# Three mask buffers and GpSimd additions in the last triple, eleven chunks of V ahead of quantisation, and the second normalisation ahead of the extrema

## The edit

- The number of V chunks done before the quantisation goes from 8 to 11, each waiting only for the load it needs; the loop over 18 chunks has V in its first 12 rounds and none in its last 6, and the V half that stood behind the loop is gone.
- Of half 1, VectorE counts three loads (0, 4, 5) and ScalarE three (1, 2, 3), where it was two and four. The first of them gives the shift before the first group normalisation. The second group normalisation stands behind one pair of extrema, where it stood behind four. The half-precision identity is cast by ScalarE, where it was VectorE. GpSimd does its bias work after the second normalisation.
- In the last triple the three masks have a spread buffer and a PSUM bank each. SyncE loads x again for these three members, and GpSimd adds it (`tensor_tensor`, 128x768) in place of the adding DMA; the last two weight parts come behind these additions.
- The statistics of the first 21 members are aggregated while the last three are underway, and put in as one tuple with the last three.

```diff
-VLEAD = CHUNKS - PAIRS - 1
+VLEAD = 11
+VPAIRS = CHUNKS - 1 - VLEAD
-ACT_LOADS = (1, 2, 3, 4)
+DVE_LOADS = (0, 4, 5)
+ACT_LOADS = (1, 2, 3)
...
+            for j in range(MEMBERS):
+                sp.wait_ge(s_query, 3 * (MEMBERS * (TRIPLES - 1) + j + 1))
+                sp.dma_start(x_last[:, j], x.rearrange("(a p) n -> p a n", p=P)[:, :, member(TRIPLES - 1, j)]
+                             ).then_inc(s_xlast[j], 16)
...
             pool.wait_ge(s_bias, 16 * 4)
+            pool.wait_ge(s_norm, 2)
...
             triple(TRIPLES - 1, tables=False)
+            for j in range(MEMBERS):
+                pool.wait_ge(s_xlast[j], 16)
+                pool.wait_ge(s_gain, 3 * (TRIPLES - 1) + j + 1)
+                v = value[:, :, member(TRIPLES - 1, j)]
+                pool.tensor_tensor(v, v, x_last[:, j], ALU.add).then_inc(s_x1_last, 1)
             weight_lo(NK - 1, 4)
             weight_lo(NK - 1, 5)
-            triple(TRIPLES, tables=False, units=False)
...
-            alternating(act, levels, 1, PAIRS)
-            v_copy(CHUNKS - 2, 0)
-            v_copy(CHUNKS - 2, 1)
+            alternating(act, levels, 1, VPAIRS + 1)
+            alternating(act, lambda c, slot, j: levels(c, slot, j, copy=False), VPAIRS + 1, PAIRS)
...
-            triple(TRIPLES, query=False)
-            spread(TRIPLES - 1, MEMBERS - 1)
+            spread(TRIPLES - 2, MEMBERS - 1)
+            act.wait_ge(s_query, 9 * TRIPLES)
+            for j in range(MEMBERS):
+                spread(TRIPLES - 1, j, last_rep[j], last=True)
...
-            alternating(pe, transposes, 0, PAIRS - 1)
-            transposes(CHUNKS - 2, 0, PAIRS - 1)
-            transposes(CHUNKS - 1, 1, PAIRS - 1, v=False)
+            alternating(pe, transposes, 0, VPAIRS)
+            alternating(pe, lambda c, slot, j: transposes(c, slot, j, v=False), VPAIRS, PAIRS)
...
-            v_half(CHUNKS - 2, 1)
...
             for j in range(MEMBERS):
-                mask_transposes(TRIPLES - 1, j)
+                mask_transposes(TRIPLES - 1, j, last_rep[j], last_mask_ps[j], last=True)
...
+            step(load_stats(1, DVE_LOADS[0], 0, 0, 1))
+            dve.tensor_scalar(shift[:, :], stats[:, 1, 0, 1:2], -1.0, None, ALU.mult).then_inc(s_shift, 1)
+            dve.wait_ge(s_shift, 1)
             group_norm(0, 0, 0, 1)
-            step(load_stats(1, 0, 0))
-            dve.tensor_scalar(shift[:, :], stats[:, 1, 0, 1:2], -1.0, None, ALU.mult).then_inc(s_shift, 1)
-            dve.tensor_copy(ident_h[:, :], ident).then_inc(s_ident, 1)
-            dve.wait_ge(s_shift, 1)
-            with dve.Fori(0, EXT_FIRST) as c:
-                extrema_of(0, c)
-            step(load_stats(1, LOADS - 1, LOADW // CHUNK))
+            load_stats(1, DVE_LOADS[0], 0, 1)
+            extrema_of(0, 0)
+            for k, i in enumerate(DVE_LOADS[1:]):
+                ins = load_stats(1, i, (k + 1) * (LOADW // CHUNK))
+            step(ins)
             act_stats()
-            group_norm(0, 1, 1, 2, 2 * (LOADW // CHUNK) + len(ACT_LOADS) // 2)
-            with dve.Fori(EXT_FIRST, LOADS) as c:
+            group_norm(0, 1, 1, 2, act_at + len(ACT_LOADS))
+            with dve.Fori(1, LOADS) as c:
                 extrema_of(0, c)
...
-            triple(TRIPLES, query=False)
-            x1_stats(TRIPLES - 1, 1)
-            x1_stats(TRIPLES - 1, 2)
+            x1_stats(TRIPLES - 2, 1)
+            for j in range(MEMBERS):
+                gain(TRIPLES - 1, j, last_mask_ps[j])
+            x1_stats(TRIPLES - 2, 2)
+
+            dve.wait_ge(s_stat2, 2 * (RCH - MEMBERS))
+            for a in range(HALVES):
+                ins = dve.bn_aggr(mv[:, a, :], stats[:, a, 0:RCH - MEMBERS].rearrange("p c s -> p (c s)"))
+            step(ins)
...
+            for j in range(MEMBERS):
+                x1_stats(TRIPLES - 1, j, last=True)
             dve.wait_ge(s_stat2, 2 * RCH)
-            group_norm(1, 2, 0, 2, RCH)
+            group_norm(1, 2, 0, 2, 2 * MEMBERS + 1, 2 * (RCH - MEMBERS) - 1)
```

More of the change, by code:

```diff
@@ L77 @@
 LOADW = PIX // LOADS
-EXT_FIRST = 4
-ACT_LOADS = (1, 2, 3, 4)
+DVE_LOADS = (0, 4, 5)
+ACT_LOADS = (1, 2, 3)
 EPS = 1e-5
@@ L220, in build @@
         mask_rep = scratch[:, 5120:5120 + RC].rearrange("p (d g k) -> p d g k", d=RT, k=MODS)
+        x_last = scratch[:, HALVES * RC:4 * HALVES * RC].rearrange("p (u a n) -> p u a n", u=MEMBERS, a=HALVES)
+        last_rep = [scratch[:, k * RC:(k + 1) * RC].rearrange("p (d g k) -> p d g k", d=RT, k=MODS) for k in range(2)]
+        last_rep.append(mask_rep)
         w_sum = scratch[:, 3072:3072 + 2 * C].rearrange("p (k o) -> p k o", k=2)
@@ L264, in build @@
         mask_ps = psum[:, 7, 0:RC]
+        last_mask_ps = [psum[:, 4 + j, 0:RC] for j in range(MEMBERS)]
         s_x = [[sem(f"x_in{a}_{i}") for i in range(LOADS)] for a in range(HALVES)]
@@ L292, in build @@
         s_x1 = [sem(f"x1_ready{j}") for j in range(MEMBERS)]
+        s_xlast = [sem(f"x_again{j}") for j in range(MEMBERS)]
+        s_x1_last = sem("x1_ready_last")
         s_raw = [sem("raw_in_first"), sem("raw_in_last")]
@@ L497, in v_copy @@
                                ACT.Identity, bias=bv_sb[:, m:m + 1]).then_inc(s_vout, 1)
+            act.wait_ge(s_cst, 16)
+            act.activation(ident_h[:, :], ident, ACT.Copy).then_inc(s_ident, 1)
             std(1, 0, 1)
@@ L552, in weights_hi, with spread @@
                         weight_hi(n, p)
-            def spread(i, j):
+            def spread(i, j, rep_=mask_rep, last=False):
+                before = 3 * i if last else 3 * i + j
                 act.wait_ge(s_col, i + 1)
-                if past(3 * i + j):
-                    act.wait_ge(s_mT, 3 * i + j)
+                if past(before) and (j == MEMBERS - 1 or not last):
+                    act.wait_ge(s_mT, before)
                 src = column_max.rearrange("p r (s d) -> p (r s) d", d=RT).rearrange(
                     "p (k j) (d g) -> p j d g k", j=MEMBERS, g=1)[:, j]
-                act.activation(mask_rep, src.broadcast_to([P, RT, P // MODS, MODS]), ACT.Copy).then_inc(s_rep, 1)
+                act.activation(rep_, src.broadcast_to([P, RT, P // MODS, MODS]), ACT.Copy).then_inc(s_rep, 1)
             def triple(i, query=True, before=True):
@@ L649, in transposes @@
             def transposes(c, slot, j, v=True):
-                if not past(c - 1):
+                if v and not past(c - 1):
                     v_half(j + VLEAD, slot)
@@ L696, in _ @@
             pe.wait_ge(s_xn[0], LOADS)
-            pe.wait_ge(s_xn[1], -(-VLEAD * CHUNK // LOADW))
-            with pe.Fori(LOADW // CHUNK, VLEAD) as c:
+            for c in range(LOADW // CHUNK, VLEAD):
+                pe.wait_ge(s_xn[1], c * CHUNK // LOADW + 1)
                 v_half(c, 0)
@@ L733, in query, with mask_transposes @@
                               ).then_inc(s_query, 1)
-            def mask_transposes(i, j):
+            def mask_transposes(i, j, rep_=mask_rep, out_=mask_ps, last=False):
                 pe.wait_ge(s_rep, 3 * i + j + 1)
-                if past(3 * i + j):
+                if not last and past(3 * i + j):
                     pe.wait_ge(s_gain, 3 * i + j)
                 for d in range(RT):
-                    last = pe.transpose(mask_ps[:, d * P:(d + 1) * P],
-                                        mask_rep[:, d].rearrange("p g k -> p (g k)"), ident)
-                last.then_inc(s_mT, 1)
+                    ins = pe.transpose(out_[:, d * P:(d + 1) * P],
+                                       rep_[:, d].rearrange("p g k -> p (g k)"), ident)
+                ins.then_inc(s_mT, 1)
             def triple(i, last=False, before=True):
@@ L807, in step, with group_norm @@
                 dve.wait_ge(dve_step, steps[0])
-            def group_norm(layer, n, lo, hi, parts=CHUNKS):
+            def group_norm(layer, n, lo, hi, tuples=2 * CHUNKS, skip=0):
                 w = hi - lo
@@ L812, in group_norm @@
                 for a in range(lo, hi):
-                    ins = dve.bn_aggr(mv[:, a, :], stats[:, a, 0:parts].rearrange("p c s -> p (c s)"))
+                    ins = dve.bn_aggr(mv[:, a, :], stats[:, a].rearrange("p c s -> p (c s)")[:, 3 * skip:3 * (skip + tuples)])
                 ins.then_inc(s_gin, 1)
@@ L834, in group_norm, with load_stats @@
                                          ALU.mult, ALU.mult).then_inc(s_norm, 1)
-            def load_stats(a, i, at):
+            def load_stats(a, i, at, lo=0, hi=LOADW // CHUNK):
                 dve.wait_ge(s_x[a][i], 16)
-                for j in range(LOADW // CHUNK):
+                for j in range(lo, hi):
                     ins = dve.bn_stats(stats[:, a, at + j],
@@ L844, in _ @@
             tuples = stats[:, 1].rearrange("p c (h s) -> p (c h) s", s=3)
-            act_at = 4 * (LOADW // CHUNK)
+            act_at = 2 * len(DVE_LOADS) * (LOADW // CHUNK)
             act_tuples = tuples[:, act_at:act_at + len(ACT_LOADS)]
@@ L951, in columns, with gain, x1_stats @@
```

(26 more changed lines are left out.)

## The computation

```python
x0 = x
n  = _gn(x)
# layer 0
a  = abs(n); q = floor(255 * (a - a.min()) / (a.max() - a.min()))     # per channel
f  = fftshift(fft2(q))
FQ = abs(ifft2(ifftshift(f * (1 in the middle 4 x 4 frequencies, 0 elsewhere))))
Q  = Wq @ FQ + bq                                                    # 256 x 9216
m  = Q.reshape(256 * 96, 96).max(axis=0)                              # 96 column maxima
V  = Wv @ n + bv
x1 = x0 + V * (1 + mask)                                             # mask spread from m
# layer 1
out = x1 + conv3x3(_gn(x1), weight_matrix)
```

## The kernel as it stood

| what | us |
|---|---|
| median of 3 runs (502.0 to 503.72) | 502.14 |
| the profiled execution / its span | 501.97 / 500.2 |
| first group normalisation ready, GpSimd begins on half 0 | 20.85 |
| second group normalisation ready, ScalarE begins on half 1 | 43.99 |
| first matmuls of V that follow the first three chunks | 55.20, on from 59.47 |
| scale of the levels ready, first level by ScalarE | 74.18 |
| first transpose of a quantised chunk | 76.07 |
| last of the 18 chunks summed | about 121.1 |
| first power of the triples (VectorE L931) | 131.70 |
| last query reduced; column maximum of the last triple (L949) ends | 230.3; 232.2 |
| gains of the last triple start | 233.77, 235.57, 237.62 |
| statistics of the last triple start | 240.65, 243.40, 245.65 |
| aggregation over 24 members starts | 246.71 |
| first matmul of the convolution | 259.17 |
| busy: PE / DVE / ACT / POOL | 425.5 (85%) / 375.5 (75%) / 220.3 (44%) / 108.3 (22%) |

### One profiled run, no edit

How to read it: one execution, slowest core, us unless ns; L and a number is a source line. 1 busy time by engine, 2 the same in 40 slices (tenths; PEclk the granted TensorE clock), 3 DMA queues, 4 the chain that set the end, 5 groups by cost and what they waited for, 6 DMA issues and landing times.

```text
span 500.2 us, 6809 instructions
## 1 busy us (share of the span) xinstructions
PE 425.5 (85%) x2198; PEld 362.4 (72%) x2198; DVE 375.5 (75%) x616; ACT 220.3 (44%) x320; POOL 108.3 (22%) x145
## 2 busy tenths in 40 slices
PE   0244899999999999995029999999999999999994
PEld 0112345565687777773029999999999999999994
DVE  5898987653368999998486895895886786786761
ACT  1183848773788888884032411411411421521100
POOL 1380000000549998987100000000000000000000
PEclk9985999999999999999559999999999999999999
DMA  8943000112318888876500003003003003003003
GB/s 340 413 200 71 0 0 2 51 43 71 94 35 164 164 162 164 164 142 99 89 1 1 1 0 127 0 2 126 0 0 126 0 0 126 1 0 126 0 0 126
DMA packets 14437, 40.41 MB, mean 81 GB/s; under 512 B 1363, under 2 KB 8150, under 8 KB 14294
## 3 DMA queue, kind: packets, MB, share of 16 engines
q0 software_dynamic: 9216, 16.52, 17.7%
q1 hardware_dynamic: 5206, 23.71, 12.1%
HBM read 30.79 MB, written 9.44 MB: 80 GB/s over the span
## 4 chain that ended last, share of the span: by engine, by line
PE 60%; DVE 15%; ACT 10%; issue 7%; POOL 3%; DMA 2%; DVEq 1%; POOLq 0%; ACTq 0%
PE psum L787 47%; PE psum L675 7%; DVE ext L858 4%; DVE scratch L931 3%; DVE stats L839 3%; ACT scratch L533 2%; PE psum L657 2%; ACT psum L524 2%; PE psum L668 2%; ACT xn L475 1%; PE psum L730 1%; ACT scratch L527 1%; POOL xn L369 1%; DMA table_ring<-inverse 1%; ACT u_w L536 1%
## 5 line engine op out<-in xcount | busy, mean ns | idle before, releaser
L787 PE MATMUL psum<-v_ring,u_w 128*128 128x384 f32 x1296 | 234.6, 343 | 9.0 <-DVE v_ring L1030 9.0
L787 PEld LDWEIGHTS psum<-v_ring,u_w 128*128 128x128 f32 x1296 | 234.3, 189 | 9.0 <-issue 9.0
L608 ACT ACTIVATE v_ring<-v_buf 128x768 fp32r<-128x768 f32 x36 | 30.5, 847 | 106.0 <-PE psum L787 100.2
L730 PE MATMUL psum<-wq_sb,scratch 128*128 128x256 f32 x288 | 72.7, 383 | 1.3 <-ACT scratch L533 1.3
L730 PEld LDWEIGHTS psum<-wq_sb,scratch 128*128 128x128 f32 x288 | 49.5, 190 | 13.6 <-ACT scratch L533 1.3
L675 PE MATMUL psum<-xn,scratch 128*128 (+1 forms) x120 | 55.9, 601 | 2.0 <-ACT value L496 2.0
L1030 DVE TENSOR_TENSOR v_ring<-v_buf,v_ring 128x768 fp32r<-128x768 f32 x36 | 34.3, 953 | 22.3 <-ACT v_ring L608 22.3
L858 DVE TENSOR_REDUCE ext<-xn x24 | 40.1, 1742 | 0.3 <-issue 0.3
L372 POOL DMA_DIRECT2D table_ring<-inverse x24 | 20.3, 849 | 92.4 <-PE psum L719 92.1
L615 ACT ACTIVATE odd_b<-psum 128x384 f32<-128x384 f32 x24 | 11.8, 492 | 61.2 <-PE psum L787 61.2
L675 PEld LDWEIGHTS psum<-xn,scratch 128*128 128x128 f32 x120 | 21.4, 190 | 22.8 <-issue 22.8
(11 more groups left out here) (98 smaller groups left out, 578.1 us busy)
## 6 DMA issues: line engine op xcount, KB each, us to landing
xn<-x SPq DMA_DIRECT2D x12, 768.0 KB, 12.0
value<-x POOLq DMA_DIRECT2D x24, 384.0 KB, 5.4
out<-value SPq DMA_DIRECT2D x6, 1536.0 KB, 5.2
table_ring<-inverse POOLq DMA_DIRECT2D x24, 288.0 KB, 5.4
region_w<-wconv SPq DMA_DIRECT2D x6, 384.0 KB, 3.2
region_w<-forward SPq DMA_DIRECT2D x1, 1728.0 KB, 19.7
scratch<-wvT SPq DMA_DIRECT2D x1, 256.0 KB, 11.3
wq_sb<-wqT SPq DMA_DIRECT2D x1, 256.0 KB, 19.9
```

The lines of the kernel that those rows point to most:

```text
L608: act.activation(split_part(p, 0), transformed(p), ACT.Copy).then_inc(s_hi, 1)
L730: pe.matmul(query_ps[:, d], fq[:, j, a, d * P:(d + 1) * P], wq_sb[:, a, :], start=a == 0, stop=False)
L787: last = pe.matmul(product(p, m).rearrange("p t w -> p (t w)"), u_w[:, n, p, wl, m * P:(m + 1) * P], v_ring[:, p % VS, vl, :, n // 3, n % ...
```

## Expected

The prediction took three stretches ahead of the convolution, each bound by another engine; head, quantisation, V half and last triple sum to 1.9 - 3.8 - 1.0 - 4.8 = -7.7 us, so 494.4 us, range 491.5 to 498 us.

## On the chip

Change in run time: -1.3%.

The kernel went from 502.35 us (502.0 to 503.72, 4 runs) to 495.96 us (495.6 to 496.68, 4 runs). The ratio is 0.987, 95% interval 0.9847 to 0.9892: 6.4 us less. The profiled executions have spans of 500.2 and 494.9 us, 5.3 us apart.

The account below looks back on a forecast made before the run.

Parts of the forecast that it names:

- the head: Before the quantisation: VectorE gains 1 to 2 us of work and waiting; first transpose 1.9 us later.
- the work behind the loop: Ahead of the first field: the V half there is gone, 1 us less, since stacking needed part of that time.
- the tail: Last triple to short aggregation: the latter near 243.4 us against 248.2 us, 4.8 us less.
- the quantisation loop: Quantisation of the chunks: five more run without a V half, VectorE then binding, 3.8 us less.
- VectorE's path: Head, up to the level scale: added statistics, removed cast and a little wait for GpSimd make 1 to 2 us more.
- V and its copies: End of the head: with six further V halves of 1.77 us on TensorE, they end near 76 us as well.
- The second normalisation: In the head: it comes some 8 us sooner, and TensorE spends that on six further V halves.
- the price of such a chunk: Quantisation, chunk without V half: VectorE passes of 0.56, 0.56 and 0.70 us, 1.9 us with gaps, against 2.66 us of TensorE.
- its way to the other side: Last chunks into triples: TensorE half idle, clock 1.2 GHz, GpSimd additions twice as long; near 505 us, slower given 0.04.
- the end of the gains: Last triple: three masks no longer take turns, so the last gain ends near 236.5 us rather than 238.6.
- the additions: Last triple: GpSimd additions of 768 columns take 2 us each, the last ending near 241 us.

## Review

### Why the prediction was right in sum, and where its steps missed

The prediction was 494.4 us with a range of 491.5 to 498 us; the time was 495.96 us. Direction and sum came out, but all four terms were mis-sized: measured against the profiled executions, the head (2.3 us), the work behind the loop (2.1 us) and the tail (0.8 us) took longer than forecast, and the quantisation loop took 2.9 us less. That the sum came within 1.6 us of the time is in part luck, since errors of both signs cancelled.

**The main cause of the 6.4 us** is double: five more chunks of the quantisation loop run without a V half, and the last triple has a shorter chain of work behind its column maximum. The loop became 6.7 us shorter, of which the head gave back 4.2 us, and the last triple 4.0 us. The two halves of the change, each put alone into the kernel before, show it. The last triple alone took 498.16 us against 502.14 us (ratio 0.9922), 4.0 us less; the head and the quantisation alone took 499.11 us, 3.0 us less (ratio 0.9941). The intervals of the two overlap (2.9 to 5.0 us and 1.8 to 4.1 us), so the times don't say which half carries more. In the profiles the tail, from the start of the last column maximum to the first matmul of the convolution, became 4.0 us shorter (28.07 to 24.08 us). Up to the second power of the triples the whole change was 1.4 us ahead of the kernel before, and the head and quantisation alone, with a higher clock of TensorE, 4.1 us. Within the tail the largest piece is that GpSimd adds x itself where a DMA did: with the adding DMA put back, and everything else of the change kept, the tail was 26.85 us in place of 24.08 us. With one mask buffer in place of three it was 25.08 us.

**The head.** The prediction put the first transpose 1.9 us later; it came 4.16 us later (76.07 to 80.23 us). The term was too small in two ways. VectorE's path grew by 3.1 us up to the level scale instead of 1 to 2: I had counted busy time and only a little waiting, and the new order makes 1.27 us of wait for a load that had not landed, 0.56 us for GpSimd's first normalisation, and 0.99 us for an operation on three numbers that ended as GpSimd's normalisation ended and had taken 0.17 us before. And the six V halves moved there ended last: ScalarE copied the last of them before it could start the first level at 78.34 us, 1.5 us behind the scale. The prediction had V and its copies end near 76 us; they ended at 78.44 us. Part of that was TensorE at half clock from 49 to 52 us: the granted clock was 0.84 from 45 to 56 us, and 1.00 in the kernel with the head and quantisation alone, where the first level started at 77.23 us. The second normalisation came 6.9 us sooner and not 8 (43.99 to 37.11 us).

**The quantisation loop.** The prediction gave a chunk without V 1.9 us of VectorE, and so 3.8 us less in all. The chunks ran at 1.39 us on VectorE and the loop became 6.67 us shorter (45.02 to 38.35 us). The step that failed is the price of such a chunk. I took 0.56 us for each of its two quantising passes from a row of four in 2.25 us, which kept step with ScalarE's levels (six in 3.77 us); back to back the pair takes 0.87 us. Nor are there gaps: the instructions overlap at their ends, so that the pass which empties PSUM (0.68 us) starts 0.79 us after the pair did, and the next pair starts 0.60 us after that. This error hid the one in the head.

**Behind the loop.** The prediction expected 1.0 us less for the V half that left; it became 1.14 us more in the profiled execution (10.61 to 11.75 us from the copy of the sums to the second power). Two things were missed. The half had filled TensorE's wait for the stacked sums, so that even at full clock its leaving gave 0.5 us: with the head and quantisation alone the stretch was 10.12 us. And without it TensorE was at half clock for a while in four of five profiles; in the whole change the V of chunk 17, the last one, took 4.65 us in place of 3.60 us. The prediction had a fall of the clock as its way to the other side, at 505 us; it did come, but cost some 1.6 us in the whole change (51.99 us from the first level to the second power, against 50.36 us in the same program at full clock), because the clock was back by the second field of the triples (1.25 us, and 1.26 us before). With the V half put back behind the loop, and the rest of the change kept, that stretch was 49.41 us and the kernel took 494.56 us; the granted clock from 119 to 127 us was 1.00 in all three profiled kernels that have the half, which makes it likely that the half keeps it up.

**The tail.** The prediction said 4.8 us less, the trace 4.0 us. The tail started 1.14 us earlier than before. So the end of the gains at 235.91 us is 0.5 us behind the 236.5 us predicted (the first gain stood behind statistics that waited for a DMA), and the additions, 1.77 us each where 2 us had been estimated, gave that back: their end at 239.66 us answers to 240.8 us, for 241 predicted. These steps hold within 0.5 us. What was missed is the copy of two numbers that took 1.47 us and ended as GpSimd's third addition ended, and behind which all statistics of the last triple stood (239.79 to 242.65 us). With that copy replaced by a reduction of one element, the reduction took 0.15 us, but the multiplication behind it, now with two SBUF inputs, took 0.87 us and ended with the addition; the tail was 23.99 us. No run is free of this wait. By an estimate from these rows it costs about 1.2 us: the 2.86 us of statistics could start near 238.6 us.

What stays open: how often each kernel meets the low clock behind the loop. Few executions have a profile, and only their granted clocks and times (ten runs of the head and quantisation alone, five at 497.2 to 498.2 and five at 500.0 to 501.4 us) tell of the others. The two kernels with and without the V half behind the loop are not told apart by their times (ratios 0.9838 and 0.987, with intervals that overlap).

### What to carry to other kernels

Price work that leaves a loop by the spacing of the engine that binds then, read from back-to-back rows, not by durations from a row that begins with a wait. Work that fills a wait of TensorE costs less than its time, and taking it out gives back less; where TensorE then stands idle, look at the granted clock of what follows. And when GpSimd takes over arithmetic at the end of a chain, look at every small VectorE operation beside it: a copy of two numbers took 1.47 us here because it ended only with GpSimd's addition.

### What the runs showed of the hardware

- Some VectorE operations on a few numbers ended with the GpSimd instruction that ran beside them, whatever their own size. A copy of two numbers a partition took 1.47 us in the whole change (it ended at 239.69 us, GpSimd's addition at 239.66 us), 0.83 us with the last-triple part alone and 1.18 us with the V half put back behind the loop; a tensor_scalar of three numbers took 0.99 us (it ended at 32.89 us, GpSimd's normalisation at 32.87 us) and in the kernel before, with GpSimd idle, 0.17 us for four. A scalar_tensor_tensor with two SBUF inputs ended so too (0.87 us), and a reduction with one input did not (0.15 us). The Trainium skill states, in SBUF — State Buffer, section Who interferes with whom, that VectorE instructions in a 2-port mode, and those with two SBUF inputs against a GpSimd instruction that reads SBUF, exclude GpSimd's for the whole instruction, and that tensor_reduce never does on trn2. The trace agrees for the scalar_tensor_tensor and the reduction, and for the copy and the tensor_scalar if they ran in such a mode, which it does not show.
- TensorE's clock after a short wait differed between executions of the same program part. In the window from 119 to 127 us it was granted 0.79 in the whole change and 1.00 with the head and quantisation alone, after 5.79 and 5.66 us busy of the 7 us ahead of it. V of chunk 17 took 3.60, 4.46 (twice), 4.65 and 6.11 us in the five profiles without the V half behind the loop. The Trainium skill states, in TensorE: Matmul & The Clock Gate, Part 1, of the start of a kernel that the number of slow matmuls varies from run to run; the trace shows the same in the middle of one.
